# Row-normalised matrix product: batch blocks as TensorE's weights, embeddings with a column of ones moving

## The edit

A block of 128 batch columns of a chunk becomes the weights, eight blocks per chunk, and the chunk's embeddings with a 65th column of ones move past each. The product then has the batch along the partitions, and its 65th column is the sum. VectorE's sums, TensorE's products with ones and the transposes are gone; VectorE copies the 64 embedding columns of each load to a tile whose 65th column was set to ones. The ring has five slots in place of nine; the last 21 chunks have a buffer of their own, loaded in pieces of 3, 3, 2, 2, 2, 2, 2, 2, 1, 1 and 1 chunks, and the chunk of 84 rows comes first. One store in place of two.

```diff
-BODY = 22
-SIZES = [CHUNK_TILE] * BODY + [2] * 3 + [1] * 4
-SLOTS = 9
+BODY = 19
+SLOTS = 5
+FIRST_ROWS = BUCKETS % P
+GROUP = 21
+PHASES = [(8, [3, 3, 2, 2, 2, 2, 2, 2, 1, 1, 1])]
...
+        product = ps("product", [P, BLOCKS, BANK])
...
         def _(sp):
+            sp.dma_start(head_x[0:FIRST_ROWS, :], source(head)).then_inc(head_landed, 16)
+            for n in range(BODY):
                 if n >= SLOTS:
                     sp.wait_ge(multiplied, n - SLOTS + 1)
-                    wait_added(sp, n - SLOTS)
...
+                sp.dma_start(ring[n % SLOTS][:], source(body[n])).then_inc(landed[n % SLOTS], 16)
+            for f in range(len(PHASES)):
+                for i, p in enumerate(phase[f]):
+                    at = piece_at(f, i)
+                    sp.dma_start(last_x[:, at:at + p[3]], source(p)).then_inc(phase_landed[f][i], 16)
...
         def _(pe):
-                    mm = nc.tensor.matmul(acc[DIM * h:DIM * (h + 1), :], slot(n)[0:k, c, BATCH:WIDTH],
-                                          slot(n)[0:k, c, HALF * h:HALF * (h + 1)],
...
+            def multiply(f, x, e, first=False, last=False):
+                for j in range(PHASES[f][0]):
+                    mm = nc.tensor.matmul(product[:, FIRST_BLOCK[f] + j, 0:M], x[:, P * j:P * (j + 1)], e,
                                           start=first, stop=last)
                 return mm
...
+            for n in range(BODY):
+                pe.wait_ge(e_ready, n + 2)
+                for c in range(C):
+                    x = ring[n % SLOTS][:, c * BATCH:(c + 1) * BATCH]
+                    mm = multiply_all(x, ring_e[n % SLOTS][:, c, :])
                 mm.then_inc(multiplied, 1)
...
+            pe.wait_ge(e_ready, BODY + 2)
+            for f in range(len(PHASES)):
+                width = PHASES[f][0] * P
+                for i in range(len(phase[f])):
+                    pe.wait_ge(phase_landed[f][i], 16)
+                    for k in range(PHASES[f][1][i]):
+                        c = sum(PHASES[f][1][:i]) + k
+                        at = GROUP * DIM + GROUP * FIRST_BLOCK[f] * P + c * width
+                        mm = multiply(f, last_x[:, at:at + width], last_e[:, c, :], last=c == GROUP - 1)
+                mm.then_inc(product_ready[f], 1)
...
         def _(dve):
+            for n in range(BODY):
+                dve.wait_ge(landed[n % SLOTS], 16 * (n // SLOTS + 1))
+                nc.vector.tensor_copy(ring_e[n % SLOTS][:, :, 0:DIM],
+                                      ring[n % SLOTS][:, C * BATCH:C * (BATCH + DIM)]
+                                      .rearrange("p (c d) -> p c d", d=DIM)).then_inc(e_ready, 1)
...
+                dve.wait_ge(product_ready[f], 1)
+                nc.vector.reciprocal(inverse[:, js], sums).then_inc(scale_ready, 1)
+                nc.vector.tensor_scalar(positive[:, js], sums, 0.0, None, ALU.is_gt).then_inc(scale_ready, 1)
+                dve.wait_ge(scale_ready, 2 * f + 2)
+                nc.vector.tensor_tensor(scaled[:, js, :], products,
+                                        inverse[:, js].unsqueeze(2).broadcast_to((P, count, DIM)), ALU.mult
+                                        ).then_inc(scaled_ready, 1)
```

More of the change, by code:

```diff
@@ L5, with layout, add @@
 P = 128
-CHUNK_TILE = 4
-BODY = 22
-WIDE = 17
-SIZES = [CHUNK_TILE] * BODY + [2] * 3 + [1] * 4
-LAST_ROWS = 96
-SLOTS = 9
-ROWS_PADDED = P * (sum(SIZES) - 1) + LAST_ROWS
+BUCKETS = 12500
+BATCH = 1024
+DIM = 64
+BLOCKS = BATCH // P
+BANK = 512
+CHUNK_TILE = 4
+BODY = 19
[3 more added lines that the diff above has]
+PHASES = [(8, [3, 3, 2, 2, 2, 2, 2, 2, 1, 1, 1])]
+def layout():
+    parts, at = [], 0
+    def add(name, chunks, rows, width):
+        nonlocal at
+        parts.append((name, chunks, rows, width, at))
+        at += rows * width
+    add("head", 1, FIRST_ROWS, BATCH + DIM)
+    for _ in range(BODY):
+        add("body", CHUNK_TILE, P, CHUNK_TILE * (BATCH + DIM))
+    for f, (blocks, pieces) in enumerate(PHASES):
+        for i, c in enumerate(pieces):
+            add(f"phase{f}", c, P, c * blocks * P + (GROUP * DIM if f == 0 and i == 0 else 0))
+    return parts, at
 def rec_kernel(nc: bass.Bass, packed: bass.AP, out: bass.AP):
@@ L18, in rec_kernel @@
     ALU = mybir.AluOpType
[L19 to L28, removed]
-    C = CHUNK_TILE
[L30 to L33, removed]
+    M = DIM + 1
+    C = CHUNK_TILE
+    parts, _ = layout()
+    head = parts[0]
+    body = [p for p in parts if p[0] == "body"]
+    phase = [[p for p in parts if p[0] == f"phase{f}"] for f in range(len(PHASES))]
+    FIRST_BLOCK = [sum(b for b, _ in PHASES[:f]) for f in range(len(PHASES))]
     ctx = ExitStack()
@@ L80, in rec_kernel @@
         block = ctx.enter_context(nc.Block())
[L82 to L99, removed]
@@ L102, in wide_count, with piece_at @@
[L102 to L112, removed]
+        def piece_at(f, i):
+            if f == 0 and i == 0:
+                return 0
+            before = GROUP * FIRST_BLOCK[f] * P + sum(PHASES[f][1][:i]) * PHASES[f][0] * P
+            return GROUP * DIM + before
@@ L114, in _, with source, blocks_of @@
+        def source(p):
+            _, _, rows, width, at = p
+            return packed[at:at + rows * width].rearrange("(p w) -> p w", w=width)
+        def blocks_of(f):
+            return slice(FIRST_BLOCK[f], FIRST_BLOCK[f] + PHASES[f][0])
         @block.sync
         def _(sp):
-            for n in range(TILES):
+            sp.dma_start(head_x[0:FIRST_ROWS, :], source(head)).then_inc(head_landed, 16)
+            for n in range(BODY):
                 if n >= SLOTS:
                     sp.wait_ge(multiplied, n - SLOTS + 1)
-                    wait_added(sp, n - SLOTS)
[L120 to L127, removed]
+                sp.dma_start(ring[n % SLOTS][:], source(body[n])).then_inc(landed[n % SLOTS], 16)
[3 more added lines that the diff above has]
+                    sp.dma_start(last_x[:, at:at + p[3]], source(p)).then_inc(phase_landed[f][i], 16)
@@ L129, in _ @@
+            for f in range(len(PHASES)):
+                js = blocks_of(f)
+                sp.wait_ge(result_ready, f + 1)
+                sp.dma_start(out[:, js.start * DIM:js.stop * DIM], result[:, js, :].rearrange("p j d -> p (j d)")
+                             ).then_inc(stored, 16)
+            sp.wait_ge(stored, 16 * len(PHASES))
         @block.tensor
         def _(pe):
-            def multiply(n, c):
-                k = rows_of(n)
-                for h in range(2):
-                    mm = nc.tensor.matmul(acc[DIM * h:DIM * (h + 1), :], slot(n)[0:k, c, BATCH:WIDTH],
-                                          slot(n)[0:k, c, HALF * h:HALF * (h + 1)],
-                                          start=n == 0 and c == 0, stop=n == LAST)
-                return mm
@@ L144, in sum_rows @@
                                           start=first, stop=last)
                 return mm
[L147 to L154, removed]
-                mm.then_inc(multiplied, 1)
[L156 to L171, removed]
+            def multiply_all(x, e, first=False):
+                for f in range(len(PHASES)):
+                    js = blocks_of(f)
+                    mm = multiply(f, x[:, js.start * P:js.stop * P], e, first=first)
+                return mm
@@ new lines, in _ @@
+            pe.wait_ge(e_ready, 1)
+            multiply_all(head_x[0:FIRST_ROWS, 0:BATCH], head_e[0:FIRST_ROWS, 0, :], first=True)
+            for n in range(BODY):
[3 more added lines that the diff above has]
+                    mm = multiply_all(x, ring_e[n % SLOTS][:, c, :])
+                mm.then_inc(multiplied, 1)
+            pe.wait_ge(e_ready, BODY + 2)
+            for f in range(len(PHASES)):
+                width = PHASES[f][0] * P
[6 more added lines that the diff above has]
+                mm.then_inc(product_ready[f], 1)
@@ L173, in _ @@
         @block.vector
         def _(dve):
[L175 to L195, removed]
@@ L199, in _ @@
[L199 to L212, removed]
-                nc.vector.tensor_tensor(scaled[:, b, :], flip[f].rearrange("p (j d) -> p j d", d=DIM),
-                                        over_block(inverse, b), ALU.mult).then_inc(scaled_ready, 1)
-            dve.wait_ge(result_zeroed, 1)
-            for f, b in enumerate(parts):
-                dve.wait_ge(scaled_ready, f + 1)
-                nc.vector.copy_predicated(result[:, b, :], over_block(positive, b),
-                                          scaled[:, b, :]).then_inc(result_ready, 1)
@@ L221, in _ @@
-        @block.scalar
[L222 to L226, removed]
-            act.wait_ge(result_ready, 2)
-            act.dma_start(out[:, HALF // 2:HALF], result[:, BLOCKS // 2:BLOCKS, :].rearrange("p j d -> p (j d)")
-                          ).then_inc(stored, 16)
+            dve.wait_ge(ones_ready, 1)
@@ new lines, in _ @@
+            dve.wait_ge(head_landed, 16)
```

(52 more changed lines are left out.)

39 lines of the change are left out of this document (15 added, 24 removed).

## The computation

```python
# inputs: 1024 x 12500, embeddings: 12500 x 64, both float32
out = jnp.matmul(inputs, embeddings)
s = jnp.sum(inputs, axis=-1, keepdims=True)
out = jnp.where(s > 0, out / s, jnp.zeros_like(out))
```

## Where the time went without the edit

| | before |
|---|---|
| time of the profiled execution | 141.97 us |
| span of the profile | 140.2 us |
| TensorE matmuls busy | 109.0 us (78%) |
| TensorE weight loads busy | 31.9 us (23%) |
| VectorE busy | 81.6 us (58%) |
| mean DMA rate over the span | 391 GB/s |
| DMA rate in most slices from 11 to 126 us | 412 to 447 GB/s |
| granted TensorE clock, mean | 0.993 of full speed |

### Its profile

How to read it: one execution, slowest core, us unless ns; L and a number is a source line. 1 busy time by engine, 2 the same in 40 slices (tenths; PEclk the granted TensorE clock), 3 DMA queues, 4 the chain that set the end, 5 groups by cost and what they waited for, 6 DMA issues and landing times.

```text
span 140.2 us, 1419 instructions
## 1 busy us (share of the span) xinstructions
PE 109.0 (78%) x628; PEld 31.9 (23%) x628; DVE 81.6 (58%) x44; ACT 1.9 (1%) x3; POOL 1.2 (1%) x8
## 2 busy tenths in 40 slices
PE   0019999979779878878878977977979977999880
PEld 0003222312212312312321321321323321232120
DVE  0000747746746846846845945945655955998633
ACT  3000000000000000000000000000000000000010
POOL 3000000000000000000000000000000000000000
PEclk9999999999999999999999999999999999999997
DMA  5999999999999999999999999999999999999302
GB/s 149 407 447 417 432 437 427 442 412 442 417 432 432 422 437 422 417 442 422 427 432 422 442 422 417 437 417 447 417 417 447 412 442 395 420 417 381 93 0 75
DMA packets 4438, 54.81 MB, mean 391 GB/s; under 512 B 496, under 2 KB 752, under 8 KB 1232
## 3 DMA queue, kind: packets, MB, share of 16 engines
q1 hardware_dynamic: 4288, 54.59, 92.7%
q10 hardware_dynamic: 144, 0.13, 0.3%
HBM read 54.45 MB, written 0.26 MB: 390 GB/s over the span
## 4 chain that ended last, share of the span: by engine, by line
DMA 85%; PE 8%; DVE 4%; issue 1%; SPq 0%; DVEq 0%
DMA ring<-in_packed_dram 85%; PE acc L134 6%; DVE wide_sum L182 2%; PE sum_ps L143 2%; DVE tail_sum L193 1%; PE flip L170 0%; DVE scaled L213 0%; DVE result L218 0%; SPq L121 0%; DVEq L36 0%; DVE positive L204 0%; DVEq L86 0%; SPq L110 0%
## 5 line engine op out<-in xcount | busy, mean ns | idle before, releaser
L134 PE MATMUL acc<-ring 128*64 128x512 f32 x392 | 92.7, 614 | 27.1 <-DMA ring<-in_packed_dram 27.1
L182 DVE TENSOR_TENSOR wide_sum<-wide_sum,ring 128x3072 f32<-128x3072 f32 x15 | 50.4, 3358 | 27.6 <-DMA ring<-in_packed_dram 27.6
L134 PEld LDWEIGHTS acc<-ring 128*64 128x64 f32 x392 | 26.6, 140 | 81.9 <-issue 54.0
L193 DVE TENSOR_TENSOR tail_sum<-tail_sum,ring 128x1024 f32<-128x1024 f32 x20 | 24.5, 1225 | 9.6 <-DMA ring<-in_packed_dram 8.9
L143 PE MATMUL sum_ps<-ring,ones 128*32 128x256 f32 (+1 forms) x200 | 16.0, 391 | 0.0
L182 DVE TENSOR_TENSOR wide_sum<-ring 128x3072 f32<-128x3072 f32 x1 | 3.4, 3358 | 15.0 <-DMA ring<-in_packed_dram 15.0
L143 PEld LDWEIGHTS sum_ps<-ring,ones 128*32 128x32 f32 (+1 forms) x200 | 3.9, 108 | 20.3 <-issue 20.3
L226 ACT COPY acc_sb<-acc 128x256 f32<-128x256 f32 x2 | 0.6, 376 | 133.2 <-PE acc L134 133.2
L193 DVE TENSOR_TENSOR tail_sum<-ring 128x1024 f32<-128x1024 f32 x1 | 1.2, 1226 | 1.8 <-DMA ring<-in_packed_dram 1.8
L200 DVE STREAM_TRANSPOSE turned<-sum_ps 128x256 f32<-128x256 f32 x1 | 0.5, 451 | 2.3 <-PE sum_ps L143 2.3
L143 PE MATMUL sum_ps<-wide_sum,ones 128*32 128x256 f32 x24 | 1.5, 379 | 0.0
(11 more groups left out here) (7 smaller groups left out, 0.8 us busy)
## 6 DMA issues: line engine op xcount, KB each, us to landing
ring<-in_packed_dram SPq DMA_DIRECT2D x22, 2176.0 KB, 42.1
ring<-in_packed_dram SPq DMA_DIRECT2D x3, 1088.0 KB, 37.3
ring<-in_packed_dram SPq DMA_DIRECT2D x3, 544.0 KB, 27.3
ring<-in_packed_dram SPq DMA_DIRECT2D x1, 408.0 KB, 19.8
out_dram<-result SPq DMA_DIRECT2D x1, 128.0 KB, 1.8
out_dram<-result ACTq DMA_DIRECT2D x1, 128.0 KB, 1.8
```

Source lines behind the costliest of these rows:

```text
L134: mm = nc.tensor.matmul(acc[DIM * h:DIM * (h + 1), :], slot(n)[0:k, c, BATCH:WIDTH], slot(n)[0:k, c, HALF * h:HALF * (h + 1)], start=n == ...
L182: nc.vector.tensor_tensor(wide_sum[:], before, slot(n)[:, 0:ADDED, 0:BATCH], ALU.add).then_inc(wide_added, 1)
L193: nc.vector.tensor_tensor(tail_sum[:], before, slot(n)[:, c, 0:BATCH], ALU.add).then_inc(tail_added, 1)
```

## Timing with the edit

The kernel now needs 144.7% more time.

The changed kernel takes 347.16 us, the median of four runs (347.14 to 347.25), beside 141.87 us of the kernel before: 2.447 times as long (95% interval 2.441 to 2.453). The forecast was 139.9 us, with 182 as the upper end of its range.

A forecast was written before the change was run, and what follows sets the result against it. The input stream was taken as the bound, its last landing staying near 132.2 us. An end of 5.7 us, from 132.5 to about 138.2, made the kernel 2.0 us shorter: 139.9 us for 141.84, range 138.6 to 182.

The forecast's parts named there:

- 0.055 us, if the load stays hidden: TensorE's products: a 65-column matmul scaled from 0.43 us for 512 columns, 16 pairs a chunk taking 0.9 us.
- four transposes with 128-column loads: End of the kernel before: evidence weighed on load pace, starts about 0.12 us apart, part of that waiting for the copy.
- strongest way to slower: TensorE's products: weight load sets the pace, 0.107 us a pair, 1.7 us a chunk, kernel about 180 us; slower 0.39.
- the stated sum: Kernel's end: last chunk's products 1.1 us, reciprocal and comparison 0.35, scaling 0.76, select 0.77, handing over 0.2, store 2.5; together 5.7.
- the landing that it had named: End of the input stream: last load lands near 132.2 us, unchanged or within half a microsecond.
- off the path: VectorE's sums during the stream: removing their 82 us was claimed to pay nothing.
- 2.0 were forecast: Whole kernel: a shorter end was to save 2.0 us, giving 139.9 for 141.84.

## Looking back

### Why the prediction was wrong

**The main cause** is TensorE's pace, in two factors that multiply. The weights became 128 columns wide and the matmul short, so the load is no longer hidden: at the upper clock (2.4 GHz) a pair, one record of each, takes 112 ns. And with these pairs from the start the clock stayed at its lower level (1.2 GHz), where a pair takes 213.5 ns; 1552 of them are 331 of the span's 345 us. With 192 columns moving in the first 17 chunks and the changed kernel's own 65 columns afterwards, the clock rose, the same pairs took 112 ns, and the kernel took 204.48 us, although it moved more columns. With the operands back in their old roles and all the rest of the change kept (sums left out), it took 139.43 us beside 142.01 of the kernel before.

**How the rise of 205 us divides.** An estimate: all 1552 pairs at 111.7 ns would be 173 us, and with the 9.8 us ahead of them, the 4.2 behind and the 1.8 between span and time the kernel would take 189 us. Taken in this order, about 47 us are the load's width, and about 158 the clock.

**The step that failed: "0.055 us, if the load stays hidden".** The forecast scaled the long matmul down to 65 columns and took the load for free, as it had been behind matmuls of 0.43 us. At the upper clock a pair takes the longer of its two parts: 112 ns with 128 weight columns and 65 moving, 162.5 with 128 and 192, 58 with 64 and 65, 57 with 32 and 65. The 55 ns were right for the matmul alone; the load of 128 columns, on which it waits, costs twice that. The forecast had weighed one row of the kernel before against it: four transposes with 128-column loads that started about 0.12 us apart. That row could not decide. Those matmuls moved 128 columns, and the forecast's own scaling gives 0.43 x 128 / 512 = 0.107 us for them, as much as the load was priced at.

The Trainium skill has the price of a load on the page "TensorE: Matmul & The Clock Gate", section "LDWEIGHTS (loading the stationary operand)": time goes with the number of weight columns, about P / 1.2 in ns for P columns, so an estimate of 107 ns for 128. The traces come near it at the upper clock, with 112 ns, and measure twice that at the lower, 213.5 ns.

**The step that was missing: the level of the clock.** The forecast's strongest way to slower had half of the mechanism, a load that sets the pace, and priced it at 107 ns, for which it named no row; it came to 180 us, and the estimate above is 189. But no term of the forecast stands for the level of the clock: its 55 ns come from a record of a kernel that was granted 0.993 of full speed, and its 107 ns are near the 112 of the upper level alone. In the changed kernel load records last 333 ns from first to last; with 192 columns moving, loads of the same width start out as long and last 190 ns once the clock is up. The same page of the Trainium skill says, in "What's actually happening", that the lower level is the default and that activity releases it. The traces agree that a kernel starts there: pairs with 192 columns took 320 ns up to 13 us and 162.5 behind 14 us. They agree on the release for some kinds of work and not for the changed kernel: the clock rose with 192 columns past 128 weights and with 65 past 64, and with 65 past 128 it did not, though TensorE worked without a gap for 331 us. Once raised, it stayed up through 81 chunks of those same pairs. Why the short pairs could hold the level and not reach it was not tried.

**What was right.** The end of the kernel is shorter, and near the stated sum: with the operands back in their old roles, the last landing is at 132.25 us and the end 5.4 us later, where 5.7 were forecast and 8.0 were needed before. The forecast counted its 5.7 from 132.5 us, 0.3 behind the landing that it had named, and gave no reason for that. VectorE's sums were off the path: without them the last landing stayed where it was, 132.25 us for 132.17. The kernel with 64 weight columns per block, bound by the stream again with half of the products left out, took 140.81 us beside 142.01, a gain of 1.2 where 2.0 were forecast. All of it only holds while a chunk takes TensorE less than its arrival, 1.32 us; at 16 x 213.5 ns it takes 3.4.

### What to carry to other kernels

Which operand becomes the weights sets how many weight columns are loaded per moving column: at 64 weight columns for 512 moving the loads were free, at 128 for 65 they were the whole time. Before swapping roles, price the pair as the longer of load and matmul, with the load taken from a row of its width with short work beside it. And price TensorE at its lower clock as well: here a stream of short matmuls behind wide loads never raised it in 331 us.

### What the runs showed of the hardware that was not expected

More work can be faster: 192 moving columns for 65 brought the kernel from 347.16 to 270.14 us.

A granted clock of 1.00 in a stretch isn't proof of the upper level. The view says 1.00 for all of the kernel after, whose page has no clock row, and also for the stretch of 320 ns pairs ahead of the rise with 192 columns. A recorded 0.50, as at 23 to 26 us with 64 weight columns, agrees with the durations. Where no change of the clock is recorded, the duration of a record decides: the same load lasts 333 ns at one level and 190 at the other.
